# Halved last group, single output tiles, one-operation inner units and fillers in a decoder layer

## What was changed

1. In the second layer the last group's output is scaled and split for tokens 0 to 255 and then for 256 to 511. The output products of a tile wait for its half alone.
2. The output products of tiles 1 to 3 are issued tile by tile, the last two groups together.
3. In the second and third layer norm VectorE scales the last tile, from the subtracted mean and the inverse deviation; ScalarE scales the other three.
4. Two products of the identity with itself, written where nothing is read, stand ahead of each tile's transpositions.
5. A VectorE unit is one operation: max(w x, -b), where b is the unit's bias; the b that this leaves out goes, times its output weight, into the bias of the contraction. ScalarE and VectorE have four units each in both halves; before, ScalarE had four and then five.
6. The contraction takes the units of the two engines in turn, and both halves are contracted ahead of the output products of the first. GpSimd adds the output bias to tiles 2 and 3 after VectorE's last unit.

```diff
 FT = M * INNER // P
-ACT_FT = (4, 5)
+ACT_FT = 4
 SELF, CROSS, FFN = 0, 1, 2
...
     return layer * (STEPS - 2) + n + 1 - (n >= KT * ALL_ADDED + KT - 1)
+def ln_count(layer, t):
+    return QT * layer + t + 1 - max(layer - 1, 0)
...
                     pool.wait_ge(ln_stats, n + 1)
-                    if layer:
-                        pool.wait_ge(ln_out, n - QT + 1)
+                    if layer == FFN and t == QT - 1:
+                        pool.wait_ge(ln_last, CROSS)
+                    elif layer:
+                        pool.wait_ge(ln_out, ln_count(layer - 1, t))
                     pool.tensor_tensor(ln[:, t, 0:1], mv[:, t, 1:2], eps[:, :], ALU.add).then_inc(ln_small, 1)
...
                 pool.wait_ge(turn_full, QT + t + 1)
+                if t == 2:
+                    pool.wait_ge(relu_dve, 2 * (FT - ACT_FT))
                 pool.tensor_tensor(res[:, t], res[:, t], b_out, ALU.add).then_inc(bias_added, 1)
...
             attention(CROSS, between_cross)
-            round_out(CROSS, NGRP - 1)
+            for h, ts in enumerate(HALVES):
+                act.wait_ge(half_scaled, h + 1)
+                act.activation(o_hi[:, NGRP - 1, ts], inv_sum[:, ts], ACT.Identity).then_inc(half_hi, 1)
             normalised(CROSS, 0)
...
             round_turned(FFN, 1, x_hi)
-            normalised(CROSS, 3)
             round_turned(FFN, 2, x_hi)
...
                 act.wait_ge(units_copied, h + 1)
-                for f in range(ACT_FT[h]):
+                for f in range(ACT_FT):
                     inner(h, f)
-                    if h and f == 0:
+                    if h and f == 1:
                         round_units(0)
             round_units(1)
-            for t in range(QT):
+            for t in range(QT - 1):
                 normalised(FFN, t)
...
                 dve.bn_aggr(mv[:, t], bn[:, :]).then_inc(ln_stats, 1)
+            def last_normalised(layer):
+                t = QT - 1
+                dve.wait_ge(ln_small, 4 * (QT * layer + t) + 3)
+                dve.tensor_scalar(res[:, t], out_tile(layer, t), mv[:, t, 0:1], ln[:, t, 2:3], ALU.subtract,
+                                  ALU.mult).then_inc(ln_last, 1)
...
                 low_out(layer, NGRP - 2)
+                if layer == CROSS:
+                    return
                 take_sums(layer, NGRP - 1)
...
                 if n == 12:
                     dve.wait_ge(fcol_in, 96)
-                    dve.scalar_tensor_tensor(b_inner[:, :], w1c[:, :], b_in[:, 0:1], b1c[:, :], ALU.mult,
-                                             ALU.add).then_inc(b_ready, 1)
+                    link(dve.scalar_tensor_tensor(b_inner[:, :], w1c[:, :], b_in[:, 0:1], b1c[:, :], ALU.mult,
+                                                  ALU.add))
+                    dve.tensor_scalar(floor[:, :], b_inner[:, ACT_FT:FT], -1.0, None, ALU.mult)
+                    link(dve.tensor_tensor(part[:, :], b_inner[:, ACT_FT:FT], w2c[:, ACT_FT:FT], ALU.mult))
+                    link(dve.reduce_sum(shift[:, 0:1], part[:, :], AX.X))
+                    dve.tensor_tensor(b_g[:, :], b_g[:, :], shift[:, 0:1], ALU.add).then_inc(b_ready, 1)
                     dve.tensor_tensor(pairs[:, :], ident[:, 0:M], ident[:, M:P], ALU.add).then_inc(pairs_ready, 1)
             attention(CROSS, between_cross)
+            def inverse_half(h):
+                ts, bs = HALVES[h], slice(8 * h, 8 * h + 8)
+                link(dve.reciprocal(inv_col[:, bs], inv_sum[:, ts].rearrange("p (b r) -> p b r", r=32)[:, :, 0]))
+                link(dve.transpose(inv_sum[:, ts].rearrange("p (b r) -> p b r", r=32),
+                                   inv_col[:, bs].unsqueeze(2).broadcast_to([P, 8, 32])))
+                dve.tensor_tensor(inv_sum[:, ts], O_ACC[:, ts], inv_sum[:, ts], ALU.mult).then_inc(half_scaled, 1)
+            def low_half(h):
+                ts = HALVES[h]
+                dve.wait_ge(half_hi, h + 1)
+                dve.tensor_tensor(o_lo[:, NGRP - 1, ts], inv_sum[:, ts], o_hi[:, NGRP - 1, ts],
+                                  ALU.subtract).then_inc(half_split, 1)
+            dve.wait_ge(s_full, 2 * NGRP)
+            dve.wait_ge(o_split, 2 * NGRP - 1)
+            link(dve.transpose(inv_sum[:, HALVES[0]], S_ACC[:, HALVES[0]]))
+            dve.wait_ge(o_full, 2 * NGRP)
+            inverse_half(0)
+            dve.transpose(inv_sum[:, HALVES[1]], S_ACC[:, HALVES[1]]).then_inc(s_read, 1)
+            dve.wait_ge(s_read, 2 * NGRP)
+            low_half(0)
+            inverse_half(1)
+            low_half(1)
             for t in range(QT):
                 output(CROSS, t)
-            for t in range(QT):
+            low_turned(FFN, 0, x_hi, x_lo)
+            last_normalised(CROSS)
+            for t in range(1, QT):
                 low_turned(FFN, t, x_hi, x_lo)
             def inner(h):
...
                 dve.wait_ge(units_full, h + 1)
                 dve.tensor_copy(units[:, h], UNIT_IN[h]).then_inc(units_copied, 1)
                 dve.wait_ge(units_copied, h + 1)
-                for f in range(ACT_FT[h], FT):
-                    last = dve.tensor_scalar(hidden[h][:, f], units[:, h], w1c[:, f:f + 1], b_inner[:, f:f + 1],
-                                             ALU.mult, ALU.add)
-                link(last)
-                dve.tensor_scalar(hidden[h][:, ACT_FT[h]:FT], hidden[h][:, ACT_FT[h]:FT], 0.0, None,
-                                  ALU.max).then_inc(relu_dve, 1)
+                for f in range(ACT_FT, FT):
+                    dve.tensor_scalar(hidden[h][:, f], units[:, h], w1c[:, f:f + 1], floor[:, f - ACT_FT:f - ACT_FT + 1],
+                                      ALU.mult, ALU.max).then_inc(relu_dve, 1)
             def low_units(h):
                 ts = slice(S // 2 * h, S // 2 * (h + 1))
...
             low_units(0)
-            output(FFN, 0)
-            output(FFN, 1)
             low_units(1)
-            output(FFN, 2)
-            output(FFN, 3)
+            for t in range(QT):
+                output(FFN, t)
+            last_normalised(FFN)
...
-            def warm(calls):
+            def warm(calls, out=X[0]):
                 for _ in range(calls):
-                    pe.matmul(X[0][:, 0:P], ident[:, :], ident[:, :], start=True, stop=True)
+                    pe.matmul(out[:, 0:P], ident[:, :], ident[:, :], start=True, stop=True)
...
                 for g in groups:
-                    if t == 0:
+                    if layer == CROSS and g == NGRP - 1:
+                        pe.wait_ge(half_split, t // 2 + 1)
+                    elif t == 0:
                         pe.wait_ge(o_split, NGRP * layer + g + 1)
...
                 out = turned_tile(layer, t)
-                pe.wait_ge(ln_out, QT * (layer - CROSS) + t + 1)
+                if layer == FFN and t == QT - 1:
+                    pe.wait_ge(ln_last, CROSS)
+                else:
+                    pe.wait_ge(ln_out, ln_count(layer - 1, t))
                 for k in range(KT):
...
                         turn_max(layer, NGRP - 1)
-                for t in range(QT - layer):
+                for t in range(1 if layer else QT):
                     out_products(layer, t, (NGRP - 2,))
...
             out_products(CROSS, 0, (NGRP - 1,))
-            out_products(CROSS, QT - 1, (NGRP - 2,))
             for t in range(1, QT):
-                out_products(CROSS, t, (NGRP - 1,))
+                out_products(CROSS, t, (NGRP - 2, NGRP - 1))
             pe.wait_ge(s_read, 2 * NGRP)
-            pe.wait_ge(o_scaled, 2 * NGRP)
+            pe.wait_ge(half_scaled, 2)
             for t in range(QT):
+                warm(2, S_ACC)
                 turn(FFN, t)
...
             def contract(h):
-                for f in range(FT):
-                    if f < ACT_FT[h]:
-                        pe.wait_ge(relu_done, sum(ACT_FT[:h]) + f + 1)
+                for n, f in enumerate((0, 1, ACT_FT, ACT_FT + 1, 2, 3, ACT_FT + 2, ACT_FT + 3)):
+                    if f < ACT_FT:
+                        pe.wait_ge(relu_done, ACT_FT * h + f + 1)
                     else:
-                        pe.wait_ge(relu_dve, h + 1)
+                        pe.wait_ge(relu_dve, (FT - ACT_FT) * h + f - ACT_FT + 1)
                     c = M * (f % 2)
-                    pe.matmul(UNIT_OUT[h][c:c + M], w2_blocks[:, f, :], hidden[h][:, f], start=f < 2, stop=f >= FT - 2,
+                    pe.matmul(UNIT_OUT[h][c:c + M], w2_blocks[:, f, :], hidden[h][:, f], start=n < 2, stop=n >= FT - 2,
                               tile_position=(0, c)).then_inc(contracted, 1)
             def residual(t):
...
                         last = pe.matmul(out_tile(FFN, t), x[:, P * t:P * t + P], w, start=t == 0 and n == 0, stop=n == 2)
                     last.then_inc(out_full, 1)
+            contract(0)
             residual(1)
-            contract(0)
+            contract(1)
+            unit_outputs(0)
             residual(2)
             residual(3)
-            unit_outputs(0)
```

(11 more changed lines are left out.)

## The program it belongs to

```python
def _L0_xattn_ref(Q, K, V, mask, Wq, Wk, Wv, Wo):      # 16 heads of 32
    ...
    scores = jnp.einsum('bhqd,bhkd->bhqk', q, k) / jnp.sqrt(jnp.float32(Dk))
    attn = jax.nn.softmax(scores, axis=-1)
    ctx = jnp.einsum('bhqk,bhkd->bhqd', attn, v)
    ctx = ctx.transpose(0, 2, 1, 3).reshape(B, S, E)
    return ctx @ Wo.T

def _L0_ffn_ref(x, Win, bin_, W1, b1, W2, b2, Wout, bout):   # M = 64, 16 inner units each
    s = jnp.einsum('btd,dm->btm', x, Win) + bin_
    h = jax.nn.relu(s[..., None] * W1 + b1)
    g = jnp.einsum('btmh,mh->btm', h, W2) + b2
    return jnp.einsum('btm,md->btd', g, Wout) + bout

x = _layernorm(x + _L0_attn_ref(x, ...), axis=-1)
x = _layernorm(x + _L0_xattn_ref(x, ctx_1024, ctx_1024, mask_1_bf0, ...), axis=-1)
x = _layernorm(x + _L0_ffn_ref(x, ...), axis=-1)
```

## Where the time went without the edit

| | us |
|---|---|
| time, median of 3 runs (lowest to highest) | 261.32 (260.94 to 263.06) |
| the profiled execution's own time | 262.68 |
| span of its slowest core | 260.9 |
| spans of its eight cores | 256.5 to 260.9 |
| busy in the span: TensorE | 239.3 |
| busy: VectorE | 187.2 |
| busy: ScalarE | 146.8 |
| busy: GpSimd | 142.8 |

### Profiler output for the unedited kernel

One profiled execution on the slowest core, in us unless ns is written; L12 is line 12 of the kernel. 1 busy time (PEld: TensorE's weight loads), 2 busy tenths in 40 slices (PEclk: granted clock), 3 DMA queues, 4 the chain that ended last, 5 costly groups with the idle time before them and its releaser, 6 DMA issues.

```text
span 260.9 us, 3569 instructions; the slowest of 8 cores (256.5 to 260.9 us)
## 1 busy us (share of the span) xinstructions
PE 239.3 (92%) x1184; PEld 146.7 (56%) x1184; DVE 187.2 (72%) x256; ACT 146.8 (56%) x270; POOL 142.8 (55%) x159
## 2 busy tenths in 40 slices
PE   7989889999879899999998999999999999997981
PEld 7768668644325344335886888654543545475740
DVE  2479899978547989845696158967589898266852
ACT  3556641476368568561677343387675686507452
POOL 2099860749059777530078029039895867218333
PEclk9999999999979999999999999999999999998998
DMA  6997769970910130029449469771000000000004
GB/s 162 301 347 219 171 143 245 222 182 16 227 45 5 23 138 3 3 55 309 148 154 211 93 142 211 189 187 43 3 4 0 3 4 0 0 3 3 0 0 161
DMA packets 12122, 28.50 MB, mean 109 GB/s; under 512 B 4421, under 2 KB 4679, under 8 KB 11208
## 3 DMA queue, kind: packets, MB, share of 16 engines
q1 hardware_dynamic: 12104, 28.28, 40.9%
HBM read 14.44 MB, written 1.05 MB: 59 GB/s over the span
## 4 chain that ended last, share of the span: by engine, by line
PE 49%; DVE 14%; POOL 12%; DMA 10%; issue 7%; ACT 5%; SPq 1%; POOLq 0%; DVEq 0%; ACTq 0%
PE x L1240 9%; PE g L1357 8%; PE g L1220 7%; PE g L1200 6%; PE o_acc L1266 6%; DMA raw<-c_wv 4%; DMA raw<-c_wk 4%; PE x L1319 3%; PE s_acc L1282 3%; POOL acc L506 3%; DVE acc L979 2%; DMA prob<-xT 2%; POOL w_lo L456 2%; DVE acc L969 2%; POOL w_lo L575 2%
## 5 line engine op out<-in xcount | busy, mean ns | idle before, releaser
L922 DVE TENSOR_REDUCE neg_max<-x 128x2 f32<-128x1024 f32 x64 | 75.4, 1214 | 18.1 <-PE x L1240 17.9
L705 ACT ACTIVATE prob<-g 128x512 f32<-128x512 f32 x112 | 60.9, 596 | 31.3 <-PE g L1357 30.8
L1357 PE MATMUL g<-q_stack,k_stack 98*128 98x512 f32 x128 | 47.9, 443 | 4.9 <-ACT prob L705 3.1
L1357 PEld LDWEIGHTS g<-q_stack,k_stack 98*128 98x128 f32 x128 | 22.1, 190 | 40.9 <-ACT prob L705 24.7
L1240 PE MATMUL x<-k_stack,q_stack 96*128 96x512 f32 x128 | 39.0, 406 | 1.1 <-DMA q_stack<-o_lo 0.7
L506 POOL TENSOR_TENSOR acc<-prob 128x512 f32<-128x512 f32 x16 | 21.5, 1370 | 18.7 <-DMA q_stack<-prob 11.3
L1266 PE MATMUL o_acc<-prob,values 128*32 128x512 f32 x224 | 30.7, 620 | 0.2
L1240 PEld LDWEIGHTS x<-k_stack,q_stack 96*128 96x128 f32 x128 | 23.0, 189 | 9.3 <-DVE neg_max L922 2.9
L506 POOL TENSOR_TENSOR acc<-res,prob 128x512 f32<-128x512 f32 x16 | 21.4, 1366 | 10.6 <-PE s_acc L1282 5.7
L534 POOL TENSOR_TENSOR ln<-bn_mv,eps 128x1 f32<-128x1 f32 x12 | 3.1, 258 | 39.1 <-DVE bn_mv L1013 39.0
L518 POOL TENSOR_TENSOR acc<-acc,prob 128x512 f32<-128x512 f32 x18 | 24.0, 1356 | 0.3
(11 more groups left out here) (173 smaller groups left out, 451.6 us busy)
## 6 DMA issues: line engine op xcount, KB each, us to landing
k_stack<-prob SPq DMA_DIRECT2D x42, 128.0 KB, 2.4
q_stack<-o_hi SPq DMA_DIRECT2D x16, 128.0 KB, 4.9
q_stack<-acc SPq DMA_DIRECT2D x14, 128.0 KB, 2.3
prob<-xT SPq DMA_DIRECT2D x4, 256.0 KB, 5.9
prob<-a_wq SPq DMA_DIRECT2D x4, 256.0 KB, 9.0
acc<-rotary SPq DMA_DIRECT2D x2, 512.0 KB, 7.9
res<-rotary SPq DMA_DIRECT2D x2, 512.0 KB, 10.9
raw<-a_wv SPq DMA_DIRECT2D x1, 1024.0 KB, 8.4
```

The lines of the kernel that those rows point to most:

```text
L705: act.activation(p_tile(layer, n)[:, c], G[i % NG][:, :], ACT.Exp, scale=SCALE).then_inc(g_evac, 1)
L922: dve.reduce_max(neg_max[:, a % 2, col:col + 2], X[n % NX][:, :].rearrange("p (t k) -> p t k", t=2), AX.X, negate=True).then_inc(x_done, 1)
L1357: pe.matmul(g_bank(("score", layer, n, c))[:, :], k_stack[0:98, slot, P * kt:P * kt + P], q_stack[0:98, slot, :], start=True, stop=True).t ...
```

## A guess before measuring

From 226 us on, the prediction saw one chain of TensorE, VectorE, GpSimd and ScalarE taking turns. Savings of 0.9 + 0.7 + 0.9 + 0.4 - 0.1 = 2.8 us take 261.3 to 258.5 us, range 256.9 to 260.4 us.

## On the chip

Faster: a run takes 0.69% less time than it did.

Over 20 executions of each kernel the changed one took 260.86 us in the median and the kernel before 262.47 us. The ratio is 0.9931 with a 95% interval of 0.9912 to 0.9949, so the change saves 0.69% (0.51 to 0.88%), which is 1.8 us (1.3 to 2.3 us). The kernel before stood 1.15 us higher here than in the three executions that the prediction started from (261.32 us). Five executions of the changed kernel and one of the kernel before ran far above the rest (up to 282.29 us), with one or both dies at a lower clock; the ratio leaves them out, the medians of 20 do not, and without them the changed kernel's median is 260.47 us.

A forecast was written before the change was run, and what follows sets the result against it.

The forecast's parts named there:

- the order of the feed-forward part: Feed-forward part: contracting both halves first hides the second half's rounding, a TensorE wait of 1.12 us; 0.9 us gained.
- the last transpositions 0.9 us earlier: Second layer's end: with the last group in halves, tiles no longer wait for all 512 tokens; last transpositions 0.9 us earlier.
- The clock, 0.7 us by the fillers: Transpositions and input projection: the lower clock level costs about 1.1 us; fillers partly close the gaps before it, 0.7 us.
- fillers and half-sized operations: Cost term of the sum: extra half-sized operations and fillers may return 0.1 us.
- The last scaling on VectorE, 0.4 us: Very end: the last tile needs no GpSimd product and goes to VectorE, about 0.4 us.
- Units of one operation: Feed-forward part: one operation replaces affine step and separate maximum, so the contraction is not held; no term in the sum.
- The way to the other side: Last stage: clock falls despite fillers; fillers and VectorE's scaling delay ready transpositions; 262 us. Slower by over 1%: chance 0.03.

## Review

### Why the prediction was right and wrong

**The main cause of the measured gain** is the order of the feed-forward part. In the kernel before, TensorE was idle for 1.12 us while ScalarE and VectorE rounded the second half behind its contraction. Contracting both halves first hides that. With this order alone put back in the changed kernel, the wait of 1.12 us returned and the tail (from the start of the last group's products to the start of the last scaling) grew from 27.3 to 28.3 us, by 0.93 us, half of the 1.81 us by which the tail shrank on cores whose clock did not fall (29.13 to 27.32 us). The prediction said 0.9 us; right.

**The direction and the size.** Forecast was a gain of 2.8 us, measured was 1.8 us (1.3 to 2.3 us). The time measured, 260.86 us, lies 2.4 us above the 258.5 us forecast and above its range (256.9 to 260.4 us), and 1.15 us of that is the kernel before standing higher over 20 executions than over three. The rest comes mainly from two terms of the sum that were set too high, the last transpositions and the clock; 0.3 us that the sum left out came back by the units of one operation.

**The step that failed: the last transpositions 0.9 us earlier.** The prediction took this from scaling the last attention group in halves. They came 0.22 us earlier, and the input projection behind them started 0.1 us earlier on cores whose clock held. The prediction saw that a tile no longer waits for all 512 tokens; it did not see what the new order of products takes away. Before, the third group's products of tiles 0, 1 and 2 covered the scaling and splitting of the last group. Afterwards only tile 0's did, the first half's low part came too late, and TensorE stood idle for 0.28 us and lost about 0.56 us with the restart, so that the last statistics began 8.49 us into the tail and not at 7.9 us as forecast (8.61 us before). The fillers took another part: without them the last transpositions came 0.3 us earlier still. That they might stand in front of ready transpositions had been named as a danger, but the sum allowed only 0.1 us for them and the half-sized operations together.

The second half of the error is what the chain was thought to wait for. With tile 1's third-group products put ahead of the wait too, the output products ended 0.62 us earlier, and the tail shrank by only 0.16 us. VectorE does the last tile's new scaling ahead of tile 1's low part, and the input projection waits for this low part: its first product starts 0.82 to 0.83 us after the low part begins, on all eight cores of four kernels. So earlier transpositions bring nothing behind that point as long as this low part comes no earlier. Whether the low part ahead of the scaling would bring more was not run. The halves as built, with their order of products, are worth 0.18 us: with the group scaled whole the tail was 27.50 instead of 27.32 us.

**The clock, 0.7 us by the fillers: about right for some cores, wrong as a term of the sum.** In the kernel before, five of eight cores fell to 1.2 GHz at the transpositions, with tails 0.5 to 1.0 us longer; the core that the prediction read was one of them, with 0.65 us. With the group scaled whole and no fillers a fall cost 1.0 us. The prediction took one core's loss for the kernel's. Put into the kernel before by themselves, the fillers held the clock on all eight cores, and the kernel's time did not move measurably (ratio 0.9997, 0.9978 to 1.0016, so at most 0.6 us less). In the changed kernel the clock held without them too, and taking them out shortened the tail by 0.16 us, where 0.1 us had been allowed for fillers and half-sized operations. With neither fillers nor halves two of eight cores fell, so either one seems to be enough. The falls were counted in one profiled execution of each kernel. The mean granted clock over all executions used fits them (0.987 for the kernel before and with neither, 0.989 for the changed kernel with fillers and without them), but how often a core falls, and why one does and another does not, stays open.

The Trainium skill says in "TensorE: Matmul & The Clock Gate", section "What's actually happening", that the clock has two levels, that it is set by how busy TensorE has recently been, and that its timing does not restart with the kernel. The traces agree: granted clocks of 0.50 and 1.00, and cores of one execution that fell or did not in the same stretch of the same kernel, after the same idle time of 0.50 us.

**The last scaling on VectorE, 0.4 us: right in kind, smaller.** From the start of the last output products to the last scaling it took 3.39 us before and 3.12 us after, a gain of 0.27 us. ScalarE's scaling needs GpSimd's fourth small operation, VectorE's does not. The order of the feed-forward part has no share in it: with that order put back the stretch stayed at 3.11 us.

**Units of one operation: a gain that the sum left at nothing.** With the feed-forward order of before put back, the stretch from the input projection's end to the last output products took 9.84 us, against 10.14 us before. These 0.30 us belong to the units of one operation, their even split between the engines and the contraction that takes the two engines' units in turn; no run parts the three. The maximum that is gone had taken VectorE 0.69 us in the first half and 0.56 us in the second.

The parts add up on a core whose clock held: 0.28 us up to the end of the input projection, 0.30 us by the units, 0.96 us by the order (0.93 us in the run that undid it) and 0.27 us at the end make 1.81 us. A core whose clock fell before gained 2.5 us (29.79 to 27.32 us).

**The way to the other side** (fillers too short, the clock falls all the same, 262 us) did not come: no core of the changed kernel fell in its profile. Its other half, fillers and the new scaling in front of ready work, did come, at a cost of 0.16 us for the fillers.

### What to carry to other kernels

Before a dependent block is cut in halves, count which independent work covered the wait: if the new order moves that work behind the wait, the stall eats the gain. Where TensorE waits for two other engines to round its own result, look for a second contraction of the same kind to put into the gap; here that alone gave half of what was won. Read a clock loss on all cores, not on the slowest, before it is booked as a gain, and align timelines at an event that the change does not touch.

### What the runs showed of the hardware

- In the kernel before, TensorE's clock fell to 1.2 GHz on five of eight cores in the third or fourth of four short bursts of transpositions, with idle gaps of 0.33 to 0.35, 0.66 to 0.67 and 0.50 us ahead of the first three. The three cores that held had nearly the same gaps (0.36 to 0.38, 0.64 to 0.67 and 0.50 us), so the gaps alone do not settle it. Without fillers but with halves, the gaps ahead of the last three bursts were 0.32 to 0.34, 0.50 and 0.27 to 0.28 us, and no core fell.
- In the kernel before, filler products of 0.6 us ahead of each burst kept the clock at 2.4 GHz on all eight cores of the profiled execution, and yet the kernel on eight cores was not measurably faster.
- VectorE's maximum over 1,024 float32 elements in SBUF took 0.69 us, its scaling of 512 elements out of PSUM 0.80 us, so less than half as many elements a microsecond. The Trainium skill, "VectorE: DVE Perf Modes", section "Why PSUM operands drop a tier", says that a float32 operand in PSUM loses the doubled rate; these two rows agree, though the two operations are not the same.
